# Four edits in a graph and feed-forward kernel: edge indices fetched for four groups at once, a residual stage on ScalarE and TensorE, a widened first projection, and a top-k search with ranking

### Which function is being tuned?

```python
x = x + L0_gnn(layernorm(x), ...)   # one-head graph attention
x = x + L0_ffn(layernorm(x), ...)   # top-2 of 8 experts, chosen once from the mean of all rows
x = x + L1_gnn(layernorm(x), ...)   # eight-head edge attention
x = x + L1_ffn(layernorm(x), ...)   # MLP on the rows with the 6249 largest router scores

# L0_gnn
h = x @ Wv + bv
q = h @ wq + bq
k = h @ wk + bk
e = q[src] + k[dst]
c = where(e > 0, e, 0.2 * e)
attn = softmax of c over the edges that share dst
out = segment_sum(h[src] * attn[:, None], dst)
```

### What does the change do?

In `edges0` GpSimd copies the indices of four groups with one instruction, into one half of a buffer of two halves, ahead of the DMAs of the group before them. In `project0` the weights get two columns (Wv·wq and Wv·wk, made once on VectorE), so that q and k come out of the same product as h; the normalisation moves to ScalarE with a shift made on GpSimd; buffers go from 4 to 8 deep; stores move from ScalarE's queue to SP's; the load of the first edge of each row moves behind the tile loads. In `finish0` the normalisation moves to ScalarE, with a shift made on GpSimd, and the running sum to a TensorE matmul with a column of ones. The two fills of `acc` move from VectorE (in `constants` and in `project1`) to ScalarE (in `item_tables` and at the start of `feed_forward0`). In `select1` the key is cut in 18 and 14 bits, three bits are settled in a round, and ties at the last value are ranked by two matmuls and a scan, where they were searched by row number before.

```diff
@@ constants
-            v.memset(s.acc[:, :, :], 0.0)
@@ item_tables
+            @block.scalar
+            def _(act):
+                act.activation(s.acc[:, :, :], s.ones[:, 0:1].unsqueeze(2).to_broadcast([P, TILES, ACOLS]), ACT.Copy,
+                               scale=0.0)
@@ project0, gpsimd
-                roots(g, s.half, ve, rs, m_var, m_rs)
+                def root(i, u):
+                    t = number(i, u)
+                    g.wait_ge(m_var, t + 1)
...
+                    g.tensor_tensor(rs[:, u:u + 1], ve[:, u:u + 1], s.half[:, :], ALU.pow).then_inc(m_rs, 1)
+                    g.wait_ge(m_rs, t + 1)
+                    g.sem_inc(s.passed, 1)
+                    g.tensor_scalar(shift[:, u:u + 1], mv[:, u, 0:1], rs[:, u:u + 1], -1.0, ALU.mult, ALU.mult
+                                    ).then_inc(m_shift, 1)
@@ project0, tensor
-                        last = pe.matmul(pH[u % 2][:, :], xT[:, u, k, :], w[:, k, :], start=k == 0, stop=k == KD - 1)
+                        last = pe.matmul(pH[u % 2][:, 0:D + 2], xT[:, u, k, :], w[:, k, :], start=k == 0,
+                                         stop=k == KD - 1)
@@ project0, scalar
+                    act.activation(xn[:, u, :], xin[:, u, :], ACT.Identity, bias=shift[:, u:u + 1],
+                                   scale=rs[:, u:u + 1]).then_inc(m_xn, 1)
...
-                def store(i, u):
-                    act.wait_ge(m_hq, DEPTH * i + u + 1)
-                    act.dma_start(s.hq_d[ds((DEPTH * i + u) * P, P), :], hq[:, u, :]).then_inc(m_st[u], 16)
@@ project0, vector
-                    v.tensor_scalar(xn[:, u, :], xin[:, u, :], mv[:, u, 0:1], rs[:, u:u + 1], ALU.subtract,
-                                    ALU.mult).then_inc(m_xn, 1)
...
-                    v.tensor_tensor(hq[:, u, 0:D], pH[u % 2][:, :], rows[:, 0, :], ALU.add).then_inc(m_hb, 1)
...
-                    v.tensor_tensor_reduce(junk[:, 0, :], hq[:, u, 0:D], rows[:, 1, :], 1.0, 0.0, ALU.mult,
-                                           ALU.add, hq[:, u, D:D + 1])
-                    v.tensor_tensor_reduce(junk[:, 1, :], hq[:, u, 0:D], rows[:, 2, :], 1.0, 0.0, ALU.mult,
-                                           ALU.add, kcol[:, u:u + 1]).then_inc(m_dot, 1)
...
+                    v.tensor_tensor(hq[:, u, :], pH[u % 2][:, 0:D + 2], bias[:, :], ALU.add).then_inc(m_hq, 1)
@@ edges0, gpsimd
+                def fetch_indices(b, h):
+                    g.tensor_copy(idx[:, h, :, :], s.src_t[:, ds(b * GROUP, IRUN * GROUP), :].rearrange(
+                        "p (r n) c -> p r (n c)", r=IRUN)).then_inc(m_idx, 1)
+
                 def gather(i, u):
-                    b = RING * i + u
-                    if not first(i):
+                    b = 2 * IRUN * i + u
+                    h, r = u // IRUN, u % RING
+                    if not first(i) or u >= RING:
 
                         g.wait_ge(m_sum, 2 * (b - RING + 1))
-                    g.tensor_copy(idx[:, u, :], s.src_t[:, ds(b * GROUP, GROUP), :]).then_inc(m_idx, 1)
-                    g.wait_ge(m_idx, b + 1)
-                    g.sem_inc(s.passed, 1)
+                        g.sem_inc(s.passed, 1)
+                    if u % IRUN == 0:
+                        g.wait_ge(m_idx, 2 * i + h + 1)
+                        g.sem_inc(s.passed, 1)
+                    if u % IRUN == IRUN - 1:
+                        fetch_indices(b + 1, 1 - h)
                     for n in range(COLS):
...
@@ finish0
+                    act.activation(x1[:, u, 1, :], x1[:, u, 0, :], ACT.Identity, bias=shift[:, u:u + 1],
+                                   scale=rs[:, u:u + 1]).then_inc(m_xn, 1)
...
+                    pe.matmul(pS[0:1, :], s.ones[:, 0:1], x1[:, u, 1, :], start=first(i) and u == 0,
+                              stop=isinstance(i, int) and (i, u) == LAST_TILE).then_inc(m_sum, 1)
...
-                    v.tensor_scalar(x1[:, u, 1, :], x1[:, u, 0, :], mv[:, u, 0:1], rs[:, u:u + 1],
-                                    ALU.subtract, ALU.mult).then_inc(m_xn, 1)
...
-                    v.tensor_tensor(s.xsum[:, :], s.xsum[:, :], x1[:, u, 1, :], ALU.add).then_inc(m_sum, 1)
...
+                    v.bn_stats(st[:, u, :], x1[:, u, 0, :]).then_inc(m_bn, 1)
+                    if fill:
+                        residual(*fill)
+                    v.wait_ge(m_bn, t + 1)
@@ feed_forward, scalar (feed_forward0 alone)
+                if normed:
+                    act.activation(s.acc[:, :, 0:D], s.ones[:, 0:1].unsqueeze(2).to_broadcast([P, TILES, D]), ACT.Copy,
+                                   scale=0.0)
                 act.wait_ge(m_set, 1)
@@ project1
-                v.memset(s.acc[:, :, 0:D], 0.0)
@@ select1
-    BITS = (16, 16, 14)
-    DIGIT = 3
+    LOW = 14
+    HIGH = 32 - LOW
+    STEP = 3
+    CANDS = 2 ** STEP - 1
...
+                        link(v.tensor_scalar(cand[:, :], s.iota[:, 1:1 + CANDS], unit, now, ALU.mult, ALU.add))
+                        link(v.tensor_tensor(over[:, :, :], digit.unsqueeze(1).to_broadcast([P, CANDS, TILES]),
+                                             cand[:, :].unsqueeze(2).to_broadcast([P, CANDS, TILES]), ALU.is_ge))
+                        counted(v.tensor_reduce(cnt[:, :], over[:, :, :], X, ALU.add))
+                        link(v.tensor_scalar(got[:, :], pc[:, 0:CANDS], need[:, 0:1], None, ALU.is_ge))
+                        link(v.tensor_reduce(hits[:, :], got[:, :], X, ALU.add))
+                        link(v.tensor_scalar(new, hits[:, :], unit, now, ALU.mult, ALU.add))
```

More of the change, by code:

```diff
@@ L365, in sb @@
             return ctx.enter_context(nc.sbuf_tensor(name, shape, dt))
-        w = sb("a_w", [P, KD, D])
-        rows = sb("a_rows", [P, 3, D])
+        w = sb("a_w", [P, KD, D + 2])
+        rows = sb("a_rows", [P, 2, D])
+        bias = sb("a_bias", [P, D + 2])
         bqk = sb("a_bqk", [P, 2])
[L370 to L374, removed]
@@ L385, in project0 @@
-        m_bn, m_mv, m_var, m_rs, m_xn, m_T, m_xT, m_h, m_hb, m_dot, m_hq, m_k = (
-            s.sem("a_" + n) for n in ("bn", "mv", "var", "rs", "xn", "T", "xT", "h", "hb", "dot", "hq", "k"))
+        dot = sb("a_dot", [P, 2])
+        junk = sb("a_junk", [P, 2 * (KD + 1), D])
+        xin = sb("a_xin", [P, LONG, D])
+        st = sb("a_st", [P, LONG, 6])
+        mv = sb("a_mv", [P, LONG, 2])
+        ve = sb("a_ve", [P, LONG])
+        rs = sb("a_rs", [P, LONG])
+        shift = sb("a_shift", [P, LONG])
@@ new lines, in project0 @@
+        xn = sb("a_xn", [P, LONG, D])
+        xT = sb("a_xT", [P, LONG, KD, P])
+        hq = sb("a_hq", [P, LONG, D + 2])
+        pT = [ctx.enter_context(nc.psum_tensor(f"a_pT{u}", [P, 2 * KD, P], F32)) for u in (0, 1)]
+        pH = [ctx.enter_context(nc.psum_tensor(f"a_pH{u}", [P, 2 * D], F32)) for u in (0, 1)]
+        m_w = s.sem("a_w")
+        m_x = [s.sem(f"a_x{u}") for u in range(LONG)]
+        m_st = [s.sem(f"a_st{u}") for u in range(LONG)]
+        m_dot, m_set, m_bn, m_mv, m_var, m_rs, m_shift, m_xn, m_T, m_xT, m_h, m_hq, m_k = (
+            s.sem("a_" + n) for n in ("dot", "set", "bn", "mv", "var", "rs", "shift", "xn", "T", "xT", "h", "hq", "k"))
@@ L388, in project0, with number, earlier @@
+        def number(i, u):
+            return LONG * i + u
+        def earlier(i, u, steps):
+            if u >= steps:
+                return i, u - steps
+            return None if first(i) else (i - 1, u - steps + LONG)
+        ends = [((TILES - n) // LONG, (TILES - n) % LONG) for n in range(LAG, 0, -1)]
         with nc.Block() as block:
@@ L394, in _, with load, store @@
                 for j, one in enumerate((bq, bk)):
                     sp.dma_start(bqk[:, j:j + 1], one.partition_broadcast(P)).then_inc(m_w, 16)
+                def load(i, u):
+                    if not first(i):
+                        sp.wait_ge(m_xn, number(i, u) - LONG + 1)
+                    sp.dma_start(xin[:, u, :], x[ds(number(i, u) * P, P), :]).then_inc(m_x[u], 16)
+                def store(i, u):
+                    sp.wait_ge(m_hq, number(i, u) + 1)
+                    sp.dma_start(s.hq_d[ds(number(i, u) * P, P), :], hq[:, u, 0:D + 1]).then_inc(m_st[u], 16)
@@ L405, in _ @@
-                turns(sp, TILES, DEPTH, load)
+                for n in range(LAG + 2, 0, -1):
+                    store((TILES - n) // LONG, (TILES - n) % LONG)
+                for u in range(LONG):
+                    sp.wait_ge(m_st[u], 16 * ((TILES - u + LONG - 1) // LONG))
             @block.gpsimd
             def _(g):
-                roots(g, s.half, ve, rs, m_var, m_rs)
+                def root(i, u):
+                    t = number(i, u)
+                    g.wait_ge(m_var, t + 1)
+                    if not first(i):
+                        g.wait_ge(m_xn, t - LONG + 1)
+                    g.sem_inc(s.passed, 1)
[4 more added lines that the diff above has]
+                                    ).then_inc(m_shift, 1)
@@ L432, in step, with normalise @@
                     transposes(i, u)
```

(171 more changed lines are left out.)

179 lines of the change are left out of this document (65 added, 114 removed).

### Where does the old version spend its time?

How to read it: one execution, slowest core, us unless ns; L and a number is a source line. 1 busy time by engine, 2 the same in 40 slices (tenths; PEclk the granted TensorE clock), 3 DMA queues, 4 the chain that set the end, 5 groups by cost and what they waited for, 6 DMA issues and landing times. The chain is left out here.

```text
span 7514.7 us, 138494 instructions
## 1 busy us (share of the span) xinstructions
PE 5719.9 (76%) x27346; PEld 4750.0 (63%) x27347; DVE 5121.3 (68%) x16132; ACT 3488.4 (46%) x9940; POOL 4257.2 (57%) x4830
## 2 busy tenths in 40 slices
PE   4478887888887884199979777777777777776399
PEld 3367676666666763199965566666666666654298
DVE  8766666666666667633346688888888888878622
ACT  1133333333333331033321477777777777764133
POOL 2377777777777774100001577777777777754122
PEclk9777777777777776599989989988898999887599
DMA  2344444444444444411115788888888888865111
GB/s 90 101 120 119 120 120 119 119 119 120 120 118 120 119 119 133 144 55 54 54 60 187 242 271 268 265 264 268 270 267 269 274 269 269 264 211 187 62 55 47
DMA packets 628641, 1211.86 MB, mean 161 GB/s; under 512 B 107668, under 2 KB 334856, under 8 KB 628582
## 3 DMA queue, kind: packets, MB, share of 16 engines
q0 software_dynamic: 244608, 752.35, 33.9%
q1 hardware_dynamic: 285236, 330.36, 13.9%
q10 hardware_dynamic: 98738, 128.50, 4.9%
HBM read 1074.36 MB, written 136.43 MB: 161 GB/s over the span
## 5 line engine op out<-in xcount | busy, mean ns | idle before, releaser
L1552 POOL DMA_INDIRECT h_R<-qv_d,h_idx x1856 | 1892.4, 1020 | 555.4 <-issue 464.9
L588 POOL DMA_INDIRECT e_R<-hq_d,e_idx x1856 | 1802.5, 971 | 712.6 <-issue 523.9
L1603 PE MATMUL h_pA<-h_R,h_OH 128*128 128x256 f32 x3712 | 1063.1, 450 | 504.4 <-ACT h_OH L1651 397.4
L654 PE MATMUL e_pA<-e_R,e_W 128*128 128x256 f32 x3712 | 1344.1, 540 | 0.0
L1603 PEld LDWEIGHTS h_pA<-h_R,h_OH 128*128 128x128 f32 x3712 | 829.8, 229 | 739.0 <-ACT h_OH L1651 406.6
L654 PEld LDWEIGHTS e_pA<-e_R,e_W 128*128 128x128 f32 x3712 | 1026.7, 283 | 228.2
L1588 PE MATMUL h_pK<-h_kt,h_OHT 128*128 128x256 f32 x3712 | 873.6, 387 | 115.0 <-DVE h_prod L1679 102.6
L1588 PEld LDWEIGHTS h_pK<-h_kt,h_OHT 128*128 128x128 f32 x3712 | 710.6, 193 | 236.5 <-DVE h_prod L1679 127.1
L1679 DVE TENSOR_TENSOR h_prod<-h_pK,h_R 128x1024 f32<-128x1024 f32 x464 | 559.7, 1218 | 375.0 <-DMA h_R<-qv_d,h_idx 352.3
L692 ACT ACTIVATE e_ab<-e_dab 128x8 f32<-128x8 f32 x232 | 48.4, 209 | 1570.0 <-DVE e_dab L804 1570.0
L1651 ACT ACTIVATE h_OH<-h_OH,h_ssum,h_minus 128x128 f32<-128x128 f32 x1856 | 739.5, 480 | 7.8
(11 more groups left out here) (314 smaller groups left out, 9109.7 us busy)
## 6 DMA issues: line engine op xcount, KB each, us to landing
h_kt<-k_d SPq DMA_DIRECT2D x928, 128.0 KB
e_drow<-drow_d SPq DMA_DIRECT2D x232, 256.0 KB
h_drow<-drow_d SPq DMA_DIRECT2D x232, 256.0 KB, 5.2
e_R<-hq_d,e_idx POOLq DMA_INDIRECT x1856
h_R<-qv_d,h_idx POOLq DMA_INDIRECT x1856, 4.7
x_d<-f_x ACTq DMA_DIRECT2D x98, 256.0 KB, 2.3
gxrow<-x_d SPq DMA_DIRECT2D x98, 256.0 KB, 2.6
qv_d<-p_qvk ACTq DMA_DIRECT2D x98, 256.0 KB, 2.1
```

Source lines behind the costliest of these rows:

```text
L588: g.indirect_dma_start(R[:, u, n // CH, n % CH, 0:D + 1], None, s.hq_d[:, :], bass.IndirectOffsetOnAxis(ap=idx[:, u, n:n + 1], axis=0)).th ...
L654: last = pe.matmul(pA[:, u % 2, half, n % 2, :], W[:, u % 2, n * CH + j, :], R[:, u, n, j, 0:D], start=j == 0, stop=j == CH - 1)
L1552: g.indirect_dma_start(R[:, r, n // CH, n % CH, :], None, s.qv_d[:, :], bass.IndirectOffsetOnAxis(ap=idx[:, k, r, n:n + 1], axis=0)).then_ ...
L1603: last = pe.matmul(pA[:, n, 0:D], OH[:, u % 2, n * CH + j, :], R[:, u % DEEP, n, j, D:], start=j == 0, stop=j == CH - 1)
```

### What were the times without the change?

| what | value |
|---|---|
| time, median of 3 runs | 7510.91 us (7509.1 to 7526.3) |
| profiled execution: time, span | 7516.53 us, 7514.7 us |
| busy share of the span | PE 76%, DVE 68%, POOL 57%, ACT 46% |
| mean granted TensorE clock | 0.824 |
| fill of `acc` in `constants` (L179, DVE) | 21.0 us, ending at 27.2 us |

### Faster or slower?

Run time went down by 4.9%.

The kernel takes 7148.61 us (median of 4 runs, 7138.93 to 7152.93) against 7510.01 us before: a ratio of 0.9505, 95% interval 0.9494 to 0.9517.

What follows compares the result with a forecast made beforehand. Each stage ends on all engines, so its pacing engine's savings count in full (GpSimd in first edges, VectorE in first projection). Terms -220, -55, -21, -21, -35 and -40 sum to -392 us: 7120 us, range 7070 to 7195.

Steps and rivals of the forecast that it cites:

- The edge stage: First edges, paced by GpSimd: 237 us of wait and copy shrink to some 17 us of copies, -220 us.
- That TensorE can follow: First edges: TensorE, standing 473 us waiting for gathered rows, has the slack to follow GpSimd's shorter stage.
- That half of its slack goes with the closer gathers: First edges: half of TensorE's slack, with 473 us of waiting for gathered rows before, goes.
- The opposite case: First edges: TensorE gets its lower clock, 9 us a group becomes about 13, kernel some 7810 us; slower has chance 0.02.
- The first projection: First projection, paced by VectorE: 1.85 us a tile in place of 2.4, TensorE's 1.7 nearest to a bound, -55 us.
- The fills: First fill leaves the start, hidden behind the tables, -21 us; second leaves the next projection for feed-forward weight loads, -21 us.
- The residual stage: Two VectorE passes a tile go; chain to buffer return sets the pace, perhaps 1.85 us after 2.2, -35 us.
- The search: 25 sums took 14.7 + 80.3 us on TensorE; 13 larger rounds and the ranking should take about 55, -40 us.

### Why was the prediction right in its direction and range, and where its steps missed?

The forecast was 7120 us, 7070 to 7195; the kernel took 7148.6. The main cause of the 361 us is in the first edge stage (`edges0`). GpSimd issues 1856 gathers there and sets the pace with them; before the change it stopped after every eighth for 0.21 us of index copy and another 0.81 us until the next gather could use it. The change makes one copy for four groups, a group ahead, and the first to last gather takes 2373.1 us in place of 2563.0: 189.9 us, half of the gain. With this edit alone in the kernel before, the gathers took 2373.7 us and the kernel 7333.0 in place of 7510.4. With a copy for each group again, but made ahead, they took 2374.0 us and the kernel 7143.7: it was the wait, not the number of copies. Nor was it the longer loop that came with the edit: with that alone the gathers took 2552.9 us and the kernel 1.0003 times as long as before (0.999 to 1.0015).

- **The edge stage, forecast at -220 us, measured at -189.9: the mis-sized term.** The forecast took away the whole 188.7 us of wait and 48.6 us of copies and put back 17 us. But a gather that needs no copy still follows the one before it by 0.30 us, so the first gather of a group now comes 0.30 us after its predecessor in place of 1.02, and not at once: some 62 us of gaps stand at the 232 borders of groups, which the forecast put at nothing. It was helped by what it did not count: 19 issue pauses before the change, 34.6 us in all, are ordinary gaps of 0.30 us after it, which gave 29 us back. The account by rows: wait 188.7 to 2.0 us, copies 49 to 13, issue gaps 523.9 to 555.2, gathers 1802.5 to 1803.7, in sum -190.
- **That TensorE can follow: right. That half of its slack goes with the closer gathers: not borne out.** Its wait for gathered rows fell from 473 to 276 us and did not end. But in the kernel with this edit alone, whose stage is just as short, the wait was 495 us. It went with the granted clock of the stage: 276 us at 0.70 (the change), 353 at 0.74 (a copy for each group), 405 at 0.77 (the old projection), 476 at 0.80 (eight residual buffers), 495 at 0.80 (the edit alone), and in all five the gathers took 2370 to 2374 us. The opposite case, that TensorE packed closer is granted only its lower clock, did not come: the mean of the stage went from 0.72 only to 0.70, between the two levels (0.5 and 1.0 of full speed), and its sums of messages from 540 to 572 ns each.
- **The first projection (`project0`), forecast at -55 us, measured at -70.4.** It was paced by VectorE, as forecast: VectorE was busy 218 of 233 us, and 94 of 162 after the change. With the old projection put back, the stage took 230.9 us again and the kernel 7204.7. The term that was mis-sized is TensorE's own work, put at 1.7 us a tile, with a pace of 1.85. The forecast added two rows of the kernel before that overlap, 48.3 + 119.9 us, while TensorE was busy 149 us of that window; and the two took 41.9 + 108.6 us after, at a granted clock of 1.00 in place of 0.90. The pace came out at 1.66 us. TensorE is busy 128 of 162 us and waits 48.9 for ScalarE's normalisation, so it is not its work alone that sets this pace; what does, no run here shows. In two other kernels with the same code there the stretch took 156.0 and 155.5 us, so some 6 us of it vary from one execution to the next.
- **The fills, forecast at -21 us each: right, and slightly more.** The first product starts 24.9 us earlier and the next projection's statistics come 23.9 us sooner after the feed-forward's start. ScalarE takes the same 21 us for a fill, but beside other work.
- **The residual stage (`finish0`), forecast at -35 us, measured at -22.6.** The new pace, 1.85 us a tile, was forecast and came (1.86); the pace before was 2.11 us and not 2.2, and the way from the last pass to the feed-forward took 1.1 us more. That the return of buffers sets the new pace is shown by doubling them: 1.20 us a tile, and 7079.7 us for the kernel. So most of what this edit took off VectorE was turned into waits for TensorE's sum and the store, 65.7 us with four buffers and 8.8 with eight.
- **The search, forecast at -40 us, measured at -40.5.** The 13 sums in larger rounds fill 52.8 us on TensorE (busy and waiting) where 25 sums filled 95.0.

The steps add to -372.2 us in the traces, where the forecast had -392. That they lie so close is in part luck: the edge and residual stages gave 42 us less than forecast, the projection and the fills 22 us more. Another 5.1 us lie between `project1` and `select1`, which the change does not touch; that stretch took 3080.7 to 3095.7 us in the seven traces here, so this is scatter. The medians lie 16 us closer together than the two traces, since the traced execution after was 9.7 us quicker than its median and the one before 6.5 us slower.

### What carries over to other kernels?

On an engine that issues gathers back to back, prepare the indices one turn before they are used: a copy ahead stood in the issue gap and cost nothing that could be measured, and copies waited for on the spot cost 190 us over 232 turns, 0.8 us each. When such a wait is costed, subtract the gap that stays behind when it is gone. Do not add up an engine's groups where they overlap; take its busy time in a window of the stage. When work moves off the pacing engine to others, count the buffers against the longer chain: the residual stage gave 23 us with four buffers, and its passes took 64 us less again with eight.

### What did the runs show of the hardware?

- 233 small GpSimd copies between gathers did not lengthen the stage by more than its scatter: 2374.0 us against 2370.3 to 2373.7 in four kernels with 59. A copy of 0.20 to 0.22 us and a gap of 0.16 us stand where otherwise 0.30 us of gap stands.
- In the two kernels whose gathers wait for a copy, an issue gap of 1.85 us in place of 0.30 comes once in twelve groups, 19 times in the stage, behind a group's first gather; in the five whose copies are made ahead there is none. In the kernel before (timeline of GpSimd):

```profile
1543.60 0.98 POOL L588 DMA_INDIRECT e_R<-hq_d,e_idx  x1 [0.81 <-POOL e_idx L584]
1546.43 0.97 POOL L588 DMA_INDIRECT e_R<-hq_d,e_idx  x1 [1.85 <-issue]
```

  The 19 sum to 34.6 us before and to 34.2 with the longer loop alone. So some 29 us of the gain came from these pauses going with the waits; why they come is open.
- The clock granted to TensorE in the edge stage differed between kernels with the same code there: 0.70 in the change, 0.80 with its edge edit alone and 0.80 in the change with eight residual buffers, whose code up to the end of that stage is the same as the change's. The sums of messages took 572, 510 and 514 ns on average; the stage's window was 2366, 2366 and 2365 us long.
